# Turning the tokens of tiles 8 to 14 by transposing DMA transfers, with the second context one tile ahead

## The edit

For tiles 8 to 14 ScalarE writes the high half of `x2` untransposed into `split`, VectorE the low half, and SyncE's queue turns them by four transposing transfers of 128x1024 float16 values into one of two buffers `turned`. Their scores are made two tiles later, and the scores of tile 14 in the feed-forward layer's second step. The loop over tiles 9 to 15 is written out on the engines. The second batch's context is loaded and quantised one tile earlier than before, and tile 1 is quantised one step later in tile 0. Tiles 0 to 7 and 15 are turned by TensorE as before.

```diff
+        turned = [region.rearrange("p (h v k t) -> p h v k t", h=2, v=2, k=KT // 2)
+                  for region in (r_big[:, KP * 2 * N + 4 * D:KP * 2 * N + 6 * D], r_xT)]
+        split = [r_big[:, KP * 2 * N + h * 2 * D:KP * 2 * N + (h + 1) * 2 * D].rearrange("p (v m) -> p v m", v=2)
+                 for h in range(2)]
...
+        SPLIT = range(TB, T - 1)
...
@@ SyncE
                 if more_ctx:
-                    load_ctx(1, t.t, 0)
-                    load_ctx(1, t.t, 1)
+                    load_ctx(1, t.t + 1, 0)
+                    load_ctx(1, t.t + 1, 1)
...
+            def turn(t):
+                for h in range(2):
+                    sp.wait_ge(lo_ready, t.t * 4 + 2 * h + 2)
+                    if t.t > TB:
+                        sp.wait_ge(xT_stored, 16 * (t.t - 1))
+                        sp.wait_ge(score_done, t.t - 1)
+                    for v in range(2):
+                        sp.dma_start_transpose(turned[t.odd][:, h, v, :, :], split[t.odd][:, v, h * D // 2:(h + 1) * D // 2]).then_inc(xT_turned, 16)
+
+            def split_tile(t, more_x=True):
+                turn(Tile(t.t - 1))
+                for h in range(2):
+                    sp.wait_ge(x1_written, t.t * 4 + (2 * h + 2))
+                    if more_x:
+                        load_x(Tile(t.t + 2), h)
+                    store_x1(t, h)
+                sp.wait_ge(xT_turned, turned_by_dma(t.t))
+                sp.dma_start(xT_half[t.t], turned[1 - t.odd].rearrange("p h v k t -> p (h v k t)")).then_inc(xT_stored, 16)
+
+            for t in range(9, 14):
+                split_tile(Tile(t))
...
@@ ScalarE
-            walk(act, tile, 9, 14)
-            tile(Tile(15), last=True)
+            def split_hi(t, h):
+                if t.t == TB and h == 0:
+                    act.wait_ge(q2_dve, sum(q2_by_dve(*i) for i in HALVES))
+                if t.t >= TB + 2:
+                    act.wait_ge(xT_turned, turned_by_dma(t.t - 1))
+                act.wait_ge(x2_ready, t.t + 1)
+                cols = slice(h * D // 2, (h + 1) * D // 2)
+                nc.scalar.activation(split[t.odd][:, 0, cols], x2[:, cols], ACT.Copy).then_inc(hi_ready, 2)
+
+            def split_tile(t, last=False):
+                before = Tile(t.t - 1)
+                if t.t - 2 in SPLIT:
+                    act.wait_ge(lo_ready, 4 * t.t - 4)
+                normalise(before)
+                split_hi(before, 0)
+                split_hi(before, 1)
+                if not last:
+                    quantise(Tile(t.t + 1))
+                    drain_q1T(Tile(t.t + 1))
...
@@ TensorE, score
+                if isinstance(t.t, int) and t.t in SPLIT:
+                    pe.wait_ge(xT_turned, turned_by_dma(t.t + 1))
+                if isinstance(t.t, int) and t.t > TB:
+                    pe.wait_ge(score_kept, t.t)
...
@@ TensorE, tile
+                        if not turns and (n, k) == (1, 3) and t.t - 2 in SPLIT:
+                            score(Tile(t.t - 2))
...
-            tile(Tile(9), steps=LATE)
-            walk(pe, tile, 10, 13)
-            tile(Tile(14))
-            tile(Tile(15), last=True)
+            for t in range(9, 16):
+                tile(Tile(t), last=t == 15, turns=False)
...
                 if n == 1:
+                    at[2] = lambda: score(Tile(14))
                     at[15] = lambda: turns(0)
...
@@ VectorE
+            quantise_ctx(1, 0, 0)
+            quantise_ctx(1, 0, 1)
             for n in range(4):
                 residual(Tile(0), n)
-            quantise_ctx(1, 0, 0)
-            quantise_ctx(1, 0, 1)
+            quantise_ctx(1, 1, 0)
+            quantise_ctx(1, 1, 1)
...
+            def split_lo(t, h):
+                dve.wait_ge(hi_ready, t.t * 4 + (2 * h + 2))
+                cols = slice(h * D // 2, (h + 1) * D // 2)
+                nc.vector.tensor_tensor(split[t.odd][:, 1, cols], x2[:, cols], split[t.odd][:, 0, cols],
+                                        ALU.subtract).then_inc(lo_ready, 2)
+
+            def split_tile(t, last=False):
+                before = Tile(t.t - 1)
+                if not last:
+                    bn1(Tile(t.t + 1))
+                residual(t, 0)
+                split_lo(before, 0)
+                split_lo(before, 1)
+                residual(t, 1)
+                if t.t - 2 in SPLIT:
+                    keep_score(Tile(t.t - 2))
+                residual(t, 2)
+                residual(t, 3)
```

More of the change, by code:

```diff
@@ L249, in xattn_ffn @@
         x2_turned = sem("x2_turned")
+        xT_turned = sem("xT_turned")
         hi_ready = sem("hi_ready")
@@ L498, in sums_at, with turned_by_pe, turned_by_dma @@
             return [(p, h, 2)] if i % 2 == 0 else [(p, h, 0), (p, h, 1)]
+        SPLIT = range(TB, T - 1)
+        def turned_by_pe(t):
+            return 4 * (t if t <= TB else TB + t - (T - 1))
+        def turned_by_dma(t):
+            return 64 * (t - TB)
         def walk(engine, tile, first, last):
@@ L576, in store_xT @@
                 sp.dma_start(xT_dram[t.t + (d + 1)], r_xT[:, :].bitcast(F32)).then_inc(xT_stored, 16)
+            load_ctx(1, 0, 0)
+            load_ctx(1, 0, 1)
             tile(Tile(0), more_ctx=True, at_once=True)
             walk(sp, lambda t: tile(t, more_ctx=True), 1, 6)
-            tile(Tile(7), more_ctx=True, at_once=True)
+            tile(Tile(7), at_once=True)
             tile(Tile(8), at_once=True)
-            walk(sp, lambda t: tile(t), 9, 12)
-            tile(Tile(13))
+            def turn(t):
[17 more added lines that the diff above has]
+                split_tile(Tile(t))
             def load_operand(n):
@@ L654, in _ @@
                 load_operand(n)
-            tile(Tile(14), more_x=False)
+            split_tile(Tile(14), more_x=False)
             sp.wait_ge(q1_turned, T)
@@ L661, in _ @@
                     load_codes(r)
-            tile(Tile(15), more_x=False)
+            split_tile(Tile(15), more_x=False)
             store_xT(Tile(15), 0)
@@ L799, in drain_hi @@
             def drain_hi(t, g):
-                act.wait_ge(x2_turned, t.t * 4 + (g + 1))
+                act.wait_ge(x2_turned, turned_by_pe(t.t) + (g + 1) if isinstance(t.t, int) else t.t * 4 + (g + 1))
                 if g == 0:
@@ L831, in _ @@
                         nc.scalar.activation(w0[:, w, :, :], w_ps[w % 2], ACT.Copy).then_inc(w0_odd if w % 2 else w0_even, 1)
-                if k == 4:
+                if k == 5:
                     quantise(Tile(1))
@@ L876, in _ @@
             drain_q1T(Tile(9))
-            walk(act, tile, 9, 14)
-            tile(Tile(15), last=True)
+            def split_hi(t, h):
[17 more added lines that the diff above has]
+            for t in range(9, 16):
+                split_tile(Tile(t), last=t == 15)
+            act.wait_ge(lo_ready, 4 * T - 4)
             def set_bank(n):
@@ L979, in score @@
                 pe.wait_ge(lo_ready, t.t * 4 + 4)
+                if isinstance(t.t, int) and t.t in SPLIT:
+                    pe.wait_ge(xT_turned, turned_by_dma(t.t + 1))
+                if isinstance(t.t, int) and t.t > TB:
+                    pe.wait_ge(score_kept, t.t)
+                xT = turned[t.odd] if isinstance(t.t, int) and t.t in SPLIT else turned[1]
                 for k in range(KT):
@@ L992, in _, with tile @@
             LATE = ((2, 3), (3, 2), (3, 5), (4, 0))
-            def tile(t, last=False, steps=USUAL):
+            def tile(t, last=False, steps=USUAL, turns=True):
                 before = Tile(t.t - 1, 0, 1 - t.odd)
@@ L1002, in tile @@
                     for k in range(KP):
-                        if (n, k) == steps[0]:
+                        if turns and (n, k) == steps[0]:
                             turn_x2(before, 0)
                             turn_x2(before, 1)
-                        if (n, k) == steps[1]:
+                        if turns and (n, k) == steps[1]:
                             turn_x2(before, 2)
@@ L1010, in tile @@
                             turn_q1(Tile(t.t + 1, 0, 1 - t.odd))
-                        if (n, k) == steps[3]:
+                        if turns and (n, k) == steps[3]:
                             score(before)
+                        if not turns and (n, k) == (1, 3) and t.t - 2 in SPLIT:
+                            score(Tile(t.t - 2))
                         for e in range(2):
@@ L1015, in tile @@
                     mm.then_inc(main_done, 1)
-                if steps[3] == (4, 0):
+                if turns and steps[3] == (4, 0):
                     score(before)
@@ L1314, in tile @@
                 if more_ctx:
-                    quantise_ctx(1, t.t, 0)
+                    quantise_ctx(1, t.t + 1, 0)
                 residual(t, 1)
@@ L1319, in tile @@
                 if more_ctx:
-                    quantise_ctx(1, t.t, 1)
+                    quantise_ctx(1, t.t + 1, 1)
                 residual(t, 2)
@@ L1323, in tile @@
                 residual(t, 3)
```

(13 more changed lines are left out.)

## The computation

```python
x = x + fake_quant(layernorm(x)) @ fake_quant(ctx)     # 2 batches of 1024 tokens, 2048 x 2048 context each
x2 = layernorm(x)                                      # 2048 tokens x 2048 features
dots = x2 @ cw.T                                       # 32 class scores of a token
...                                                    # layernorm, softmax, masks over tokens and classes
x = x + (x2 @ W.T + bias) * mask                       # W expanded from codebooks by codes
```

## The kernel as it stood

| what | value |
|---|---|
| median of 3 runs | 1008.46 us (1008.41 to 1008.68) |
| the profiled execution | 1007.67 us, span 1005.9 us |
| TensorE (PE) busy | 940.0 us, 93% of the span |
| VectorE (DVE), ScalarE (ACT), GpSimd (POOL) busy | 665.1, 344.7, 55.4 us |
| bytes moved by DMA | 196.58 MB, mean 195 GB/s |
| the 256 turns of `x2` (L972) | 34.6 us busy on PE, 9.7 us of idle time before them |
| the chain that ended last | PE 75%, DVE 9%, DMA 8% |

### Profiler output for the unedited kernel

How to read it: one execution, slowest core, us unless ns; L and a number is a source line. 1 busy time by engine, 2 the same in 40 slices (tenths; PEclk the granted TensorE clock), 3 DMA queues, 4 the chain that set the end, 5 groups by cost and what they waited for, 6 DMA issues and landing times.

```text
span 1005.9 us, 13702 instructions
## 1 busy us (share of the span) xinstructions
PE 940.0 (93%) x5123; PEld 423.6 (42%) x5123; DVE 665.1 (66%) x1052; ACT 344.7 (34%) x430; POOL 55.4 (6%) x158
## 2 busy tenths in 40 slices
PE   0658999989999999999999999999999999999998
PEld 0214555544555544333333333334444444444443
DVE  5786778787666536468886546647577576674733
ACT  2874354584455422323332223333112131121200
POOL 0021111220101010000000000000000000000000
PEclk9979999999999999999999999999999999999999
DMA  8985888845566656666676575434436435455332
GB/s 231 411 337 171 308 316 294 313 147 190 188 209 224 226 187 212 177 202 183 207 216 185 181 248 168 129 141 132 168 110 204 162 110 167 133 182 175 97 99 79
DMA packets 67833, 196.58 MB, mean 195 GB/s; under 512 B 7712, under 2 KB 8992, under 8 KB 63392
## 3 DMA queue, kind: packets, MB, share of 16 engines
q1 hardware_dynamic: 67776, 195.81, 59.0%
HBM read 136.99 MB, written 58.79 MB: 195 GB/s over the span
## 4 chain that ended last, share of the span: by engine, by line
PE 75%; DVE 9%; DMA 8%; issue 3%; ACT 3%; SPq 1%; POOL 1%; DVEq 0%; ACTq 0%; POOLq 0%
PE ps L1156 57%; PE ps L988 9%; PE ps L1127 5%; DMA r_ctx<-in_ctx 4%; DVE r_mid L1212 2%; DVE r_big L1202 2%; ACT r_big L815 2%; DVE r_mid L1224 1%; DMA x2T_spill<-r_mid 1%; PE ps L972 1%; DVE stats L1215 1%; DMA r_x<-in_x 1%; DMA r_x<-in_L_ffn_codebooks 1%; DMA x_spill<-r_mid 1%; DMA r_ctx<-x2T_spill 1%
## 5 line engine op out<-in xcount | busy, mean ns | idle before, releaser
L988 PE MATMUL ps<-r_big,r_q1T 128*128 128x512 f16 x1024 | 237.6, 385 | 7.7 <-ACT r_big L815 7.3
L1156 PE MATMUL ps<-r_big,r_ctx 128*128 128x512 f16 x768 | 179.5, 380 | 0.9 <-DVE r_x L1468 0.9
L988 PEld LDWEIGHTS ps<-r_big,r_q1T 128*128 128x128 f16 x1024 | 98.5, 99 | 121.7 <-ACT r_big L815 11.2
L1156 PEld LDWEIGHTS ps<-r_big,r_ctx 128*128 128x128 f16 x768 | 68.7, 98 | 105.4 <-issue 31.7
L1156 PE MATMUL ps<-r_big,r_x 128*128 128x512 f16 x480 | 104.9, 379 | 0.8 <-issue 0.8
L1156 PE MATMUL ps<-r_big 128*128 128x512 f16 x480 | 104.9, 379 | 0.0
L1420 DVE TENSOR_TENSOR r_big<-ps,r_big 128x512 f16<-128x512 f32 x72 | 49.8, 692 | 75.1 <-ACT r_big L920 74.6
L1156 PE MATMUL ps<-w,r_ctx 128*128 128x512 f16 x384 | 87.0, 379 | 0.9 <-DMA r_ctx<-x2T_spill 0.9
L920 ACT ACTIVATE r_big<-ps 128x512 f16<-128x512 f32 x72 | 43.0, 597 | 126.5 <-PE ps L1127 126.4
L913 ACT ACTIVATE r_q1T<-ps 128x512 f32<-128x512 f32 x32 | 18.9, 592 | 169.7 <-PE ps L1156 169.7
L1156 PEld LDWEIGHTS ps<-r_big,r_x 128*128 128x128 f16 x480 | 46.9, 98 | 57.6 <-ACT ps L896 1.3
(11 more groups left out here) (158 smaller groups left out, 1095.9 us busy)
## 6 DMA issues: line engine op xcount, KB each, us to landing
r_ctx<-in_ctx SPq DMA_DIRECT2D x24, 1024.0 KB, 8.9
r_ctx<-x2T_spill SPq DMA_DIRECT2D x48, 512.0 KB, 4.3
r_x<-in_x SPq DMA_DIRECT2D x32, 512.0 KB, 4.4
x_spill<-r_mid SPq DMA_DIRECT2D x32, 512.0 KB, 5.1
x2T_spill<-r_mid SPq DMA_DIRECT2D x16, 1024.0 KB, 5.6
r_ctx<-x_spill SPq DMA_DIRECT2D x48, 256.0 KB, 3.9
out<-r_ctx SPq DMA_DIRECT2D x48, 256.0 KB, 3.6
r_mid<-codes_u SPq DMA_DIRECT2D x34, 256.0 KB, 4.7
```

What stands on the lines that cost most here:

```text
L988: return pe.matmul(ps[:, n, :], lhs[:, k, :, e], q2[:, k, e, n * NB:(n + 1) * NB], start=(k == 0 and e == 0), stop=(k == KP - 1 and e == 1))
L1156: mm = pe.matmul(ps[:, bank(n), :], x[k][:, v, :], w[:, k, u, :], start=(name == "P4" and k == 0 and i == 0), stop=(k == 7 and i == 2), sk ...
```

## Timing with the edit

About level: a run takes 0.28% more time than it did.

The kernel with the change takes 1011.66 us (median of 20 runs, 1009.02 to 1017.2) and the kernel before 1008.72 us beside it; the ratio is 1.0028, with a 95% interval of 1.0017 to 1.0039. It is slower, by some 3 us; the forecast was 14.5 us faster. The profiled executions show the same way: spans of 1010.6 and 1005.9 us.

A forecast was written before the change was run, and what follows sets the result against it. The prediction took TensorE to bound the stretch: 12.3 us of turns and a 2.31 us wait in tile 9, with 1 us for context gained and taken back, gave about 14.6 us of gain: 994 us, range 990 to 1035.

The forecast's parts named there:

- TensorE bounds the stretch: In tile 13, TensorE is busy for all 16.9 us, so work leaving it shortens the kernel if DMA keeps up.
- The step that failed: Four transposing transfers of 256 KB per tile, unpriced; halves ready about 10 us into the following tile, about 10 us left.
- 1.75 us of turns: Tiles 8 to 14: eight turns delay the next product by 0.88 and again 0.87 us; removal gains 12.3 us.
- 2.3 us of a wait in tile 9: In tile 9 the second turn waited 2.31 us for VectorE's low halves; that wait was to go too.
- the 1 us: Context one tile ahead takes two quantisations out of tile 7: 1 us gained, taken back for new waits around tile 15.
- The rival in the prediction: Serial transposing transfers, some 20 us a tile; TensorE waits before each score; period about 25 us, kernel about 1050; slower 0.37.

## Review

### Why the prediction was wrong

The main cause of the measured outcome: four transposing transfers a tile stand in SyncE's queue ahead of the loads of x, the input tokens, for the tile after next. They hold the queue for 5.4 to 6.0 us, so that the left half of x is issued only 1.2 to 2.0 us ahead of the right half instead of 7.3 to 7.8 us, and they occupy the DMA engines for about 5.2 us. So the right half comes into use 6.6 to 7.9 us after its issue instead of 3.9 to 4.5, the quantised tile that is made from x misses its place among TensorE's products, and TensorE waits 1.5 to 2.8 us in each of tiles 11 to 14. With plain copies of the same bytes in place of the transposing transfers these four waits, 8.4 us in sum, are gone and the kernel takes 1000.42 us, 0.9926 of the kernel before; with the transposing ones it takes 1.0028 of it. So it is the transposing form and not the bytes; by which of its effects is shown only in part.

- **The forecast's premise, "TensorE bounds the stretch", was right for the kernel before and stopped being so with the change.** TensorE's work per tile fell from 16.88 to 15.48 us, and the tile grew to as much as 18.56 us. The prediction read which engine was full, and did not ask which chain came next: x loaded, statistics, scale, quantised, turned. Its slack was in the trace: in tiles 10 to 14 of the kernel before, the quantised tile lay ready 2.7 to 3.4 us before TensorE took it. The change spent this slack on both sides, by bringing TensorE to the turn earlier and x later.

- **The step that failed: the four added transfers were put at nothing in the sum.** The reason given was that their own results are wanted only some 10 us after they can start, a budget between the 5.6 us of one plain store and the 15.6 us of four plain loads in a row. Their results do arrive: the median is 3.3 us from issue to landing, and a score waits for them once, 2.13 us in tile 15, where their four issues took 9.31 us behind 2 MB of loads (the line below). What was not priced is what they do to other transfers in the same queue, 10.3 us between plain copies and transposing ones. Every load and store of a tile goes through that queue in order, so the length of an issue is a delay for all that follows. When the queue was held for 5.0 us a tile with almost no data, the kernel took 1004.51 us, 0.9968 of the kernel before, against 1001.49 us and 0.9942 with a hold of 2.4 us (the intervals overlap a little, the waits in tiles 11 to 14 are 4.7 and 1.4 us); when it was held for over 10 us, 1032.78 us.

```profile
334.13 9.31 SPq L609 DMA_TRANSPOSE r_mid<-r_big  x4
```

- **Another share goes with the small packets.** Plain copies of 240 bytes a piece, nearly as many packets as the transposing transfers make, took 13.6 us of the engines per tile against 11.6 us for whole rows, and the kernel 1006.22 us. Of the 10.3 us lost between plain and transposing transfers, the pieces bring back 3.1 to 4.7 us, according to the run that they are set against, and the hold of 5.0 us brings back 2.6 us. The two overlap, since the pieces also held the queue 0.9 to 1.4 us longer; no run had both at their full size without transposing, so how the rest comes about stays open. The Trainium skill, in "DMA: Bandwidth & Descriptors", section Specifications, puts the smallest transfer at line rate at 512 B; the trace agrees in direction, with about 3.6 us of the engines for 0.94 MB in pieces of 240 bytes and 1.6 us for 1 MB in rows of 2 KB. The Trainium skill, in "Advanced Engine Details and Errata", section X-Bar Transpose (TRN2), has transposing DMAs as fast as regular ones; between two buffers of SBUF this trace shows 5.2 us of the engines against 1.6, and the measurement decides.

- **The gain was too large even without these costs.** The forecast took 1.75 us of turns in each of seven tiles, 12.3 us, and 2.3 us of a wait in tile 9. With plain copies a tile went from 16.87 to 15.64 us, 1.23 us: TensorE's busy time fell by 1.57 us, and 0.33 us of it came back as a wait for the drained tokens of the next tile, which the score used to cover. In tile 9 almost nothing was won: the stretch from turn to turn there went from 19.99 to 19.74 us with plain copies and to 20.20 us with the change, because TensorE, rid of 4.1 us of turns and waiting, came to the quantised tile early and waited 4.45 or 4.91 us for it. The trace of the kernel before had this: the quantising of that tile ends at 246.29 us, 0.70 us before TensorE takes the tile (the lines below). After that wait the granted clock was 0.85 up to the next turn. So with plain copies the two stretches from the turn in tile 8 to that in tile 10 took 37.56 us, against 36.67 before; the forecast had 2 x 1.75 + 2.31 = 5.8 us of gain in them. So the best that any run showed was some 8 us and not 14.6, of which the context edits alone give about 1.5 us (ratio 0.9985, 0.9972 to 0.9998). The forecast counted 1 us for these, without a row, and took it back for new waits around tile 15; that the 1 us is near is luck.

```profile
244.20 2.09 ACT L785 ACTIVATE q<-r_x,sv 128x2048 uint8<-128x2048 f32 x1
...
246.99 0.61 PE L963 MATMUL ps<-id,q 128*128 128x128 f16 x8
```

- **The rival in the prediction was of the right kind and the wrong place.** It had slow transposing transfers, 20 us for a tile, with TensorE waiting before each score, and 1050 us. They were not that slow; only one score waited, for 2.13 us, and what TensorE waited for in tiles 11 to 14 was the quantised tile.

- **A theory of mine that fell.** GpSimd's two small steps in the same chain take 1.17 and 1.06 us instead of 0.19 us each, because VectorE's new low halves run at the same time. Holding the low halves back until GpSimd was done brought the steps back to 0.19 us and the kernel from 1011.66 to 1016.73 us; with the turns replaced by small transfers it changed 1001.49 us to 1000.59 us, within the intervals. The delay lies on the chain that TensorE waits for, but by itself it does not cost the time: with small transfers GpSimd is as slow in a tile of 15.65 us without a wait. And to hold the low halves back while x is late wins nothing, since the transposing transfers and the loads of x behind them then start later too: VectorE's waits for x in tiles 9 to 15 grew from 25.2 to 35.4 us.

- **The sum closes.** Up to the turn of the quantised tile in tile 8 the profiled execution of the kernel with the change is 0.77 us ahead; from there to the feed-forward layer it takes 129.07 us instead of 123.63; 5.44 - 0.77 is 4.67 us, and the spans differ by 4.7 us.

### What to carry to other kernels

When work goes from a full engine to a DMA queue, price it three ways: its own latency, the time for which its issue holds what stands behind it in the queue, and the DMA engines' time, which here followed neither bytes nor packets alone: about 1.6, 3.6 and 5.2 us for the same megabyte in whole rows, in as many small pieces, and transposed. Before taking work off the bounding engine, look for the next chain that meets it and how early its result lies ready; here the quantised tile was 0.7 us early in the first of these tiles and 2.7 to 3.4 us in the others. A plain copy of the same bytes in place of the special transfer is a cheap probe: it tells in one run whether bytes or the form of the transfer are at fault.

### What the runs showed of the hardware that was not expected

- A transposing transfer of 128x1024 float16 values between buffers in SBUF added 1,056 packets under 512 bytes (29,568 for 28 transfers: 37,280 against 7,712), its issue took about 1.33 us against 0.6 us for a plain one of the same size, and it landed in 3.3 us in the median.
- Transfers of 32 bytes held the queue for about 0.6 us each, as long as plain ones of 256 KB in rows of 2 KB: there the hold went by the number of transfers and not by their size. Copies in pieces of 240 bytes held it for 0.8 to 0.9 us each, and an issue that stood apart took 0.34 us.
- VectorE's subtraction with both operands in SBUF stops GpSimd's small operation until it ends: 1.16 to 1.25 and 1.06 us beside it, 0.19 us apart from it, while the subtraction that read one operand from PSUM, in the kernel before, left them at 0.19 us. The Trainium skill says this in "SBUF — State Buffer", section Who interferes with whom: a VectorE instruction with two SBUF inputs contends with a GpSimd instruction that reads SBUF. The trace agrees.
- After TensorE's wait of 4.91 us in tile 9 the granted clock was 0.89 as a mean over that tile and 0.93 over the next, between the levels of 1.2 and 2.4 GHz: 30 products took 8.72 us where 30 of the kernel before took 6.65 us. This wait cost about 2 us more than its length. The waits of 1.8 to 2.8 us in tiles 11 to 13 of the same execution were followed by a clock of 1.00.
